# Cross-attention kernel: the second query product after the first turn, a maximum ahead of a low part, two loads moved between queues

## The diff under test

Three orders, one PSUM bank and two loads are changed. On TensorE, `q 1` goes from behind `q 0` to behind `turn 0`, `m 0 2` goes ahead of `k1 1`, and `s 1` goes behind `k1 2`. On VectorE the stacking of the query weights (`weights`) goes ahead of `k1 0` and `norms`, `m 0 0` ahead of `k0 2`, and `q 1` behind `turned 0`; on ScalarE `q 1` goes behind `v 0`. `q 1` is written into a bank of `sc_ps[1]`, so `s 1` (unit 1 of pair 0) also waits for VectorE's `q 1`. The loads of the key weights and of the query block go from ScalarE's queue into SyncE's, behind the second and the fourth context chunk.

```diff
-PE_ORDER:  k0 0, k1 0, norms, k0 1, q 0, q 1, k0 2, m 0 0, m 0 1, k0 3, k1 1, m 0 2, m 0 3, v 0, turn 0, s 0, s 1, k1 2, ...
+PE_ORDER:  k0 0, k1 0, norms, k0 1, q 0, k0 2, m 0 0, m 0 1, k0 3, m 0 2, k1 1, m 0 3, v 0, turn 0, q 1, s 0, k1 2, s 1, ...
-ACT_ORDER: k0 0, k1 0, k0 1, q 0, q 1, k0 2, k0 3, rows 0, rows 1, k1 1, v 0, s 0, ...
+ACT_ORDER: k0 0, k1 0, k0 1, q 0, k0 2, k0 3, rows 0, rows 1, k1 1, v 0, q 1, s 0, ...
-DVE_ORDER: k0 0, k1 0, norms, weights, k0 1, q 0, q 1, k0 2, m 0 0, m 0 1, k0 3, m 0 2, m 0 3, parts 0, k1 1, turned 0, v 0, ...
+DVE_ORDER: k0 0, weights, k1 0, norms, k0 1, q 0, m 0 0, k0 2, m 0 1, k0 3, m 0 2, m 0 3, parts 0, k1 1, turned 0, q 1, v 0, ...
-BANKS ("q", 1): val_ps[1][:, 0:P]          BANK_BEFORE ("q", 1): ("norms",), ("k1", 1): ("q", 1)
+BANKS ("q", 1): sc_ps[1][:, 1, 0:P]        BANK_BEFORE ("q", 1): ("k0", 3), ("k1", 1): ("norms",)
             for i in range(len(C_CUT)):
                 columns_load(i)
+                if i == 1:
+                    sp.dma_start(keys_sb[:], keys_in).then_inc(keys_landed, 16)
+                if i == 3:
+                    sp.dma_start(query_sb[:], query_in).then_inc(query_landed, 16)
             act.dma_start(first_sb[:], first_in).then_inc(first_landed, 16)
-            act.dma_start(keys_sb[:], keys_in).then_inc(keys_landed, 16)
-            act.dma_start(query_sb[:], query_in).then_inc(query_landed, 16)
             def score_unit(m, u):
+                if (m, u) == (0, 1):
+                    pe.wait_ge(pro_dve, DVE_AT["q", 1])
```

More of the change, by code:

```diff
@@ L206, in stages_of @@
             return [tuple(int(w) if w.isdigit() else w for w in stage.split()) for stage in text.split(",")]
-        PE_ORDER = stages_of("""k0 0, k1 0, norms, k0 1, q 0, q 1, k0 2, m 0 0, m 0 1, k0 3, k1 1, m 0 2, m 0 3, v 0, turn 0, s 0, s 1, k1 2,
+        PE_ORDER = stages_of("""k0 0, k1 0, norms, k0 1, q 0, k0 2, m 0 0, m 0 1, k0 3, m 0 2, k1 1, m 0 3, v 0, turn 0, q 1, s 0, k1 2, s 1,
             v 1, k1 3, v 2, s 2, v 3, s 3, v 4""")
-        ACT_ORDER = stages_of("""k0 0, k1 0, k0 1, q 0, q 1, k0 2, k0 3, rows 0, rows 1, k1 1, v 0, s 0, k1 2, s 1, v 1, k1 3, rows 2, v 2, s 2,
+        ACT_ORDER = stages_of("""k0 0, k1 0, k0 1, q 0, k0 2, k0 3, rows 0, rows 1, k1 1, v 0, q 1, s 0, k1 2, s 1, v 1, k1 3, rows 2, v 2, s 2,
             v 3, s 3, v 4, read 0""")
-        DVE_ORDER = stages_of("""k0 0, k1 0, norms, weights, k0 1, q 0, q 1, k0 2, m 0 0, m 0 1, k0 3, m 0 2, m 0 3, parts 0, k1 1, turned 0, v 0,
+        DVE_ORDER = stages_of("""k0 0, weights, k1 0, norms, k0 1, q 0, m 0 0, k0 2, m 0 1, k0 3, m 0 2, m 0 3, parts 0, k1 1, turned 0, q 1, v 0,
             rows 1, k1 2, lo 0 0, v 1, k1 3, v 2, rows 2, lo 0 2, v 3, v 4, lo 0 3, m 1 0, m 1 1, m 1 2, m 1 3, parts 1, turned 1""")
@@ L224, in xattn @@
             for order in (PE_ORDER, ACT_ORDER, DVE_ORDER, POOL_ORDER))
-        BANKS = {("norms",): val_ps[1][:, 512 - NE * IP:512], ("q", 0): sc_ps[0][:, 0, :], ("q", 1): val_ps[1][:, 0:P]}
+        BANKS = {("norms",): val_ps[1][:, 512 - NE * IP:512], ("q", 0): sc_ps[0][:, 0, :], ("q", 1): sc_ps[1][:, 1, 0:P]}
         BANKS.update({("k0", c): sc_ps[1][:, c % 2, :] for c in range(NCH)})
@@ L231, in xattn @@
                       ("v", 4): max_ps[:, 1, :]})
-        BANK_BEFORE = {("k0", 2): ("k0", 0), ("k0", 3): ("k0", 1), ("v", 0): ("k1", 0), ("q", 1): ("norms",), ("k1", 1): ("q", 1),
+        BANK_BEFORE = {("k0", 2): ("k0", 0), ("k0", 3): ("k0", 1), ("v", 0): ("k1", 0), ("q", 1): ("k0", 3), ("k1", 1): ("norms",),
                        ("v", 2): ("v", 0), ("k1", 2): ("k1", 1), ("v", 4): ("v", 1), ("k1", 3): ("k1", 2)}
```

## What the kernel has to compute

```python
# hidden (4,256,160), context (4,1601,256); 20 heads of 8; the last 4 context tokens are image tokens
q, k_t, v_t = heads(hidden @ W_q), heads(text @ W_k), heads(text @ W_v)
probs_t = softmax(einsum('bhsd,bhtd->bhst', q, k_t) * Dh ** -0.5)
text_out = einsum('bhst,bhtd->bhsd', probs_t, v_t)
qsem = l2norm(einsum('bhst,bte->bhse', probs_t, text))       # 20 heads x 256 columns
sem = einsum('bhse,bne->bhsn', qsem, l2norm(ip))
fused = q @ k_ip * Dh ** -0.5 + 0.5 * sem
ip_out = (softmax(fused) * spatial_mask) @ v_ip
out = (text_out + ip_out) @ W_out + b_out + hidden
```

## The kernel as it stood

| what | us |
|---|---|
| device time, median of 3 runs | 146.69 (146.46 to 146.82) |
| device time of the profiled execution | 147.09 |
| its span (slowest core; the others 143.9 to 145.0) | 145.3 |
| VectorE busy | 93.9 |
| ScalarE busy | 88.9 |
| GpSimd busy | 53.5 |
| share of the last-ending chain on TensorE | 77% |

### Its profile

The page is one execution under the profiler, slowest core; times in us unless marked ns, Lnnn a source line. Parts: engine busy times, 40 slices in busy tenths (PEclk is TensorE's granted clock), DMA queues, the critical chain, the costliest instruction groups (busy, mean ns, idle before and its releaser), DMA issues.

```text
span 145.3 us, 3198 instructions; the slowest of 8 cores (143.9 to 145.3 us)
## 1 busy us (share of the span) xinstructions
PE 138.2 (95%) x1283; PEld 107.8 (74%) x1283; DVE 93.9 (65%) x176; ACT 88.9 (61%) x178; POOL 53.5 (37%) x63
## 2 busy tenths in 40 slices
PE   7989979999999899999999999999999999999982
PEld 7886667775777577787787787778778888888761
DVE  0025896599786888976785885867867744062652
ACT  3033659980396696875866867858849855740240
POOL 5802696542006061073251440630710710628110
PEclk9999999999999999999999999999999999999997
DMA  4898810066700000000000000000000000000000
GB/s 81 177 262 269 284 38 18 0 164 167 219 2 2 5 0 0 5 2 0 5 0 0 5 0 0 0 5 0 0 5 0 2 5 0 0 5 0 0 2 23
DMA packets 5693, 6.35 MB, mean 44 GB/s; under 512 B 1427, under 2 KB 5086, under 8 KB 5678
## 3 DMA queue, kind: packets, MB, share of 16 engines
q1 hardware_dynamic: 5150, 5.71, 14.3%
q10 hardware_dynamic: 528, 0.44, 1.4%
HBM read 4.69 MB, written 0.08 MB: 33 GB/s over the span
## 4 chain that ended last, share of the span: by engine, by line
PE 77%; DVE 11%; DMA 4%; ACT 3%; issue 2%; SPq 0%; DVEq 0%
PE val_ps L1039 22%; PE val_ps L1040 19%; PE val_ps L1042 18%; DVE mx L741 5%; DMA cT_raw<-in_ctxT 4%; PE sc_ps L1007 4%; PE val_ps L899 3%; PE max_ps L973 3%; DVE p_lo L313 2%; PE sc_ps L899 2%; PE max_ps L919 1%; ACT aug L573 1%; DVE aug L668 1%; DVE k_stack L684 1%; PE val_ps L982 1%
## 5 line engine op out<-in xcount | busy, mean ns | idle before, releaser
L1039 PE MATMUL val_ps<-aug,p_hi 128*128 128x269 f16 (+1 forms) x260 | 71.8, 279 | 0.6 <-DVE p_lo L313 0.5
L1040 PE MATMUL val_ps<-aug,p_hi 128*128 128x269 f16 (+1 forms) x260 | 71.4, 278 | 0.0
L1042 PE MATMUL val_ps<-aug,p_lo 128*128 128x269 f16 x240 | 66.7, 278 | 0.0
L593 ACT ACTIVATE p<-sc_ps 128x1024 f32<-128x1024 f32 (+1 forms) x40 | 34.9, 872 | 14.6 <-PE sc_ps L1007 14.6
L741 DVE TENSOR_REDUCE mx<-max_ps 128x2 f32<-128x1024 f32 (+2 forms) x30 | 33.9, 1131 | 13.6 <-PE max_ps L973 8.6
L595 ACT ACTIVATE p_hi<-sc_ps 128x1024 f16<-128x1024 f32 (+1 forms) x40 | 34.9, 873 | 0.0
L319 POOL COPY aug<-v_parts 128x208 f16<-128x208 f16 (+2 forms) x21 | 11.5, 549 | 59.5 <-PE val_ps L1040 59.5
L1039 PEld LDWEIGHTS val_ps<-aug,p_hi 128*128 128x128 f16 (+1 forms) x260 | 25.3, 97 | 7.9 <-issue 1.1
L1040 PEld LDWEIGHTS val_ps<-aug,p_hi 128*128 128x128 f16 (+1 forms) x260 | 25.5, 98 | 3.8
L1042 PEld LDWEIGHTS val_ps<-aug,p_lo 128*128 128x128 f16 x240 | 23.4, 98 | 4.2
L313 DVE TENSOR_TENSOR p_lo<-p,p_hi 128x1024 f16<-128x1024 f32 x20 | 24.5, 1226 | 2.4 <-ACT p_hi L595 2.1
(11 more groups left out here) (135 smaller groups left out, 138.2 us busy)
## 6 DMA issues: line engine op xcount, KB each, us to landing
c_rows<-in_ctx SPq DMA_DIRECT2D x3, 512.0 KB, 10.9
cT_raw<-in_ctxT SPq DMA_DIRECT2D x4, 208.0 KB, 7.0
k_stack<-k_hi SPq DMA_DIRECT2D x8, 103.8 KB, 2.4
image_sb<-in_image SPq DMA_DIRECT2D x1, 536.5 KB, 4.7
cT_raw<-in_ctxT SPq DMA_DIRECT2D x1, 416.0 KB, 8.3
k_stack<-k_lo SPq DMA_DIRECT2D x4, 103.8 KB, 2.4
cT_raw<-in_ctxT SPq DMA_DIRECT2D x1, 349.0 KB, 8.6
values_sb<-in_values SPq DMA_DIRECT2D x1, 228.0 KB, 10.2
```

The costliest lines, as they stand in the source:

```text
L593: nc.scalar.activation(p_32[0:n, :, s0:s0 + k, :].rearrange("p a s q -> p a (s q)"), src, ACT.Exp, bias=P_SHIFT, scale=S_SCALE)
L1039: nc.tensor.matmul(acc, hi, x_hi, start=(s == 0), stop=False)
L1040: last = nc.tensor.matmul(acc, hi, x_lo, start=False, stop=(s == NT - 1))
L1042: nc.tensor.matmul(acc, p_lo[:, par, a, s, :], x_hi, start=False, stop=False)
```

## Expected

TensorE, busy for 95% of the span, was taken as the bound. Start and filler made 1.85 us, of which 1.4 us was expected to arrive: 146.7 - 1.4 = 145.3 us, range 144.4 to 146.3, chance of faster 0.80.

## On the chip

New time over old: 0.9956, so close to no change.

| kernel | median us | lowest to highest | ratio to before, 95% interval |
|---|---|---|---|
| before | 146.77 | 146.46 to 147.57, 22 runs | |
| changed | 146.11 | 145.78 to 146.75, 22 runs | 0.9956 (0.9947 to 0.9965) |

A forecast was written before the change was run, and what follows sets the result against it.

The forecast's parts named there:

- the prologue moves the end one for one: Prologue up to the first scores at 21.47 us: whatever brings it forward should come off the end one for one.
- with the second context chunk earlier the stage behind it, and with it the end, would come 1.4 us earlier: Second half of the first key chunk, at 7.72 us after a wait for its context chunk: expected about 6.3 us.
- the way to a slower kernel: Query block behind four chunks lands near 11.3 us or later, VectorE stands at the weights: 147.4 us; slower, chance 0.08.
- the filler saves 0.45 us because TensorE is idle behind the turn anyway: Second query product, ahead of the third key chunk at 12.86 us: moving it into the wait behind the turn saves 0.45 us.
- a maximum ahead of a low part gains about 0.3 us: VectorE takes a maximum while ScalarE writes the high part, within a 1.53 us wait: about 0.3 us towards the maxima.
- the fifth context chunk lands near 11.3 us whatever TensorE does: Fifth chunk takes 8.3 us from its issue near 3 us; this caps the third key chunk's gain at about 1.5 us.
- ScalarE's context rows can hold the other heads' keys: Context rows land at 16.14 us and ScalarE takes them ahead of the other heads' keys, which can hold the gain.

## Looking back

### Why the prediction was right in its direction and wrong in its size

The forecast was 145.3 us, 1.4 us faster; the kernel took 146.11 us, 0.66 us faster. The main cause of the gain is three small moves in the orders. It is not the two moved loads, and not the second query product, which was moved behind the turn of the maxima as a filler. First, VectorE stacks the query weights ahead of the first low part of the other heads' keys; that brings the third key chunk 0.40 us closer to the start. Second and third, VectorE takes the first maximum ahead of a low part, and TensorE forms the third maximum's product ahead of a key chunk of the other heads; together they bring the turn of the maxima from 8.02 us to 7.63 us behind the third key chunk, 0.39 us. That makes 0.79 us. With all the new orders and the loads in their old place the kernel took 146.12 us against 146.92 us; with the three moves and the loads but no filler it took 146.06 us against 146.84 us; with the early weights alone 146.57 us against 146.84 us. The loads add little to the new orders: 146.11 us with them, and a mean span of the cores of 143.74 us for 143.84 us.

- **That the prologue moves the end one for one** was right. On all cores of both kernels 113.5 to 113.7 us pass from the first value product to the end.
- **That with the second context chunk earlier the stage behind it, and with it the end, would come 1.4 us earlier,** is the step that failed. The 1.4 us was taken from when the stage began on the slowest core of one execution, 7.72 us, and not from how long it had waited: 0.64 us for the chunk. Before, TensorE waited there on four of eight cores, 0.48 to 0.80 us, 0.34 us in the mean of the eight. The move took this wait away: in the five traces with the loads moved, forty cores, one weight load waited 0.16 us and no matmul waited. But there was no more to take. The stage began at 5.88 to 7.72 us before, 6.90 us in the mean, and at 5.87 to 7.09 us after, 6.61 us in the mean: 0.29 us, not 1.4 us. Over all traced kernels it is 6.04 to 6.61 us with the loads moved (five executions) and 6.60 to 6.90 us without (three), 0.4 us in the mean. What sets the stage without a wait is TensorE's own work ahead of it, here on core 0 of the changed kernel:

```profile
4.63 1.59 PE L901 MATMUL sc_ps<-cT_raw,wk_stack 128*128 128x208 f32 x4
...
6.02 1.01 PE L1101 MATMUL max_ps<-ones_sb 128*128 128x128 f32 x4
...
6.87 0.87 PE L901 MATMUL sc_ps<-cT_raw,wk_stack 128*128 128x208 f32 x4
```

The first four matmuls take 0.96 to 1.75 us on the cores of this execution and 0.97 to 1.75 us before. The profile's granted clock is 1.00, its full level, in this stretch on every core of both kernels; why the same four take so different a time was not settled.
- **Even those 0.4 us are not kept once the weights are early.** With early weights and no filler, the third key chunk began at 11.44 us with the loads moved and at 11.45 us with them in place, although the stage ahead of it had begun at 6.26 and 6.60 us. Behind four chunks, the query block holds VectorE (0.4 to 1.9 us of waiting on seven of eight cores with the loads moved, none with them in place), and the distance to the third key chunk grows to 5.5 to 6.0 us on three of the eight. The mean spans over all runs say the same: of the 0.43 us between these two kernels (144.04 and 143.61 us) the turn accounts for 0.39 us. This was named as the way to a slower kernel, with the query block at 11.3 us or later; it happened in part, as VectorE copied the block at 9.0 to 10.2 us on the cores of the changed kernel and of the one without the filler, and it took the loads' gain instead of more. With the old order of VectorE the loads alone were worth 0.60 us, so the parts alone make 1.40 us in sum and 0.66 us together (0.80 and 0.57 to 0.62 us in the mean span). The Trainium skill, "DMA: Bandwidth & Descriptors", section "Issuing engines are not separate DMA queues", says that transfers from whichever engine run on the same 16 DMA engines and interleave. The runs agree: with the key weights and the query block out of the other queue, the four 208 KB chunks landed 4.2 to 5.3 us after their issue (medians of the cores), for 5.5 to 7.0 us before.
- **That the filler saves 0.45 us because TensorE is idle behind the turn anyway** failed as well. The 0.45 us ahead of the third key chunk is there. But the product lasts longer than the gap and delays the first scores by 0.15 us, and its bank forces the second score unit behind a key chunk, which lengthens the way to the first value product from 10.20 to 10.49 us on every core. With the filler taken back, the kernel took 146.06 us.
- **That a maximum ahead of a low part gains about 0.3 us** was right in size, 0.39 us, but names only half the cause. The third maximum, which the turn follows, began 5.31 us behind the third key chunk before and 4.93 us after. Before, its product on TensorE was ready at that same moment, as it stood behind a key chunk of the other heads; by an estimate from these rows VectorE's new order alone would have gained nothing, and TensorE's alone 0.04 us. No run separates the two. The 0.3 us also never entered the forecast's sum, which has the start and the filler alone.
- **The early weights were not counted.** They were looked at only as a danger, and the wait of TensorE's weight load for them (0.46 us on four cores before, 0.39 us on a fifth) was not among the rows used. They gave 0.40 us.
- **That the fifth context chunk lands near 11.3 us whatever TensorE does** was wrong as a time: on the changed kernel's core 7 it took 6.7 us from its issue instead of 8.3 us, and the third key chunk began at 10.55 us without waiting for it. As a limit it was rightly named: the third key chunk came 1.19 us earlier in the mean of the cores (12.20 to 11.01 us), and in the trace with the earliest start of all, TensorE waited for this chunk on six of eight cores.
- **That ScalarE's context rows can hold the other heads' keys** was right as a mechanism: on one core of eight the scores came 1.95 us behind the turn. With the turned maximum taken ahead of the low part in question no core had it, and the time was 146.13 us, so it does not bound the kernel.

The sum over the two traces, start by means and the rest by medians of the cores: 0.29 us at the second half of the first key chunk, 0.88 us (5.14 to 4.26 us) from there to the third, 0.32 us (8.02 to 7.70 us) to the turned maximum, less 0.15 us to the scores and 0.29 us to the first value product, 1.05 us in all. At the first scores the means of the cores differ by 1.16 us (20.82 to 19.66 us), not far from the forecast's 1.4 us; that is luck, since the two terms that it was added up from, 1.4 and 0.45 us, gave 0.29 us and, up to there, 0.30 us, and two terms that it left out, the early weights and the maxima, gave 0.40 and 0.32 us. At the first value product the means differ by 0.86 us, a late core included. The traced execution of the kernel before has a mean span of 144.64 us, against 144.30 and 144.36 us over its two sets of timed runs, so that trace flatters the change by about 0.3 us; without this, 0.5 to 0.6 us are left. Over all timed runs the mean span fell by 0.57 to 0.62 us and the device time by 0.66 us. What the slowest of the eight cores adds to the mean was not settled.

### What to carry to other kernels

An earlier load is worth the wait that it ends, not the distance to the earliest start that one can picture: read the wait, and on all the cores, since what brings one core forward is not what brings the slowest of eight forward. Where two engines feed a step at the same moment, moving one alone gains nothing. Count a filler with what it drags along, its bank, its evictions and the work that must step aside, and compare its length with the gap. When two parts of a change act on the same stretch, ask what would hold the next stage if one of them were already in.

### What was not expected of the hardware

Two score units issued together took 0.55 us of TensorE's time up to the next key chunk (21.47 to 22.02 us before). Split around a key chunk, the first took 0.32 us (19.42 to 19.74 us) and the second another 0.32 us (21.34 to 21.66 us). The key chunk behind the first unit took 1.60 us to the next stage instead of 1.50 us, and the value matmuls behind the second unit 1.77 us instead of 1.67 us. The three differences, 0.64 for 0.55 us, 1.60 for 1.50 us and 1.77 for 1.67 us, make up the whole growth of 0.29 to 0.30 us from the first scores to the first value product, the same on all eight cores to within 0.01 us. ScalarE had no part in it: the later stages of TensorE kept their lengths, and its first exponential begins 0.43 to 0.44 us behind the first scores in every kernel.

The first matmuls on the context, four of the same shape, took 0.87 to 1.76 us across the cores of the traces, at a granted clock that the profile gives as 1.00; the next stage's start moves with them.
